# A recommendation tower: eleven one-hot tables, macros of 256 samples, ids by broadcast loads

### What does this kernel compute?

```python
e = jnp.stack([tbl_0[ids[:, 0]], tbl_1[ids[:, 1]], ..., tbl_26[ids[:, 26]]], axis=1)   # 2048 x 27 x 128
dot = jnp.einsum('bnd,bmd->bnm', e, e)
z = dot.reshape(2048, 27 * 27)[:, idx]            # the 351 pairs below the diagonal
h = jnp.concatenate([z, dense_ctx], axis=1)       # 2048 x 367
h = jnp.maximum(h @ W_top1 + b_top1, 0.0)         # 512
h = jnp.maximum(h @ W_top2 + b_top2, 0.0)         # 256
y = h @ W_top3
```

### What does the change do?

Eleven tables go through one-hot products instead of seven (nine of 1000 rows in 8 chunks, two of 1250 in 10), and 16 are gathered. The macros hold 256 samples, there are eight, and the program is unrolled. The ids of a one-hot table reach all partitions by a DMA that broadcasts a row of the transposed ids; they stay int32. One-hot chunks go into a ring of 16. `emb_t` holds 27 features to a sample instead of 32, and the rows of `W_top1` are given in the order in which the pairs now stand. The two late sides of the perceptron for the last macro are gone.

```diff
-    T = 4
+    T = 2
-    ONEHOT = [10, 15, 20, 11, 21, 18, 26]
-    BATCHES = [[0, 1, 2, 3], [5, 6, 7, 8], [12, 13, 16, 17], [22, 23, 24, 25], [4, 9, 14, 19]]
+ON_PE = [2, 5, 10, 11, 15, 18, 20, 21, 26, 1, 9]
+ON_POOL = [f for f in range(27) if f not in ON_PE]
+    RING = 16
+    NIDS = 4
+    PRO = ["U", "U", "R", "U", "R", "U", "U", "R", "U", "R", "U", "U", "R", "U", "R", "U", "U", "R", "R"]
+    HEAD = [("D", 0, 0), ("D", 0, 1), ("D", 1, 0), ("D", 1, 1)]
+    REST = ["U", ("T", 0), ("T", 1), "R", "U", ("T", 2), ("T", 3), "R", "U", ("T", 4), ("T", 5), "U", ("T", 6), "R",
+            "U", ("P", 0), ("P", 1), "U", ("P", 2), "R", "U", ("H", 0), ("H", 1), "R", "U", ("H", 2), ("H", 3), "R",
+            "U", ("G", 0), ("G", 1), "U", "R", ("S",), "U", "R"]
...
-        idsb = sb("idsb", [P, 2, HALF], fp16)
+        idsb = sb("idsb", [P, NIDS, MACRO], i32)
-        emb_t = sb("emb_t", [D, T, P, ROW], fp32)
+        emb_t = sb("emb_t", [D, MACRO, NF], fp32)
-        onehot = sb("onehot", [P, KT, HALF], f32r)
+        onehot = sb("onehot", [P, RING, MACRO], f32r)
...
+            def load_idsb(m, n):
+                u = NO * m + n
+                if u >= NIDS:
+                    sp.wait_ge(onehot_full, chunk((u - NIDS) // NO, (u - NIDS) % NO) + KTS[(u - NIDS) % NO])
+                sp.dma_start(idsb[0:RP, u % NIDS, :],
+                             ids_t[ON_PE[n]:ON_PE[n] + 1, MACRO * m:MACRO * (m + 1)].to_broadcast([RP, MACRO])
+                             ).then_inc(idsb_in[u % NIDS], 16)
...
         # gpsimd
-            with pool.Fori(1, NM * T // NS + 1) as opened:
-                for slot in range(NS):
-                    pool.wait_ge(tile_open[slot], opened)
+            for m in range(NM):
+                for t in range(T):
+                    for b in range(NB):
+                        wait(pool, rows_full, T * NB * (m - 1) + NB * t + b + 1 if m else 0)
+                        for n in range(4 * b, 4 * b + 4):
...
         # tensor
+            def onehot_unit(m, n):
+                use = USE[("U", m, n)]
+                bank = turned[use % 2]
+                wait(pe, turned_out, use - 1)
+                for k in range(KTS[n]):
+                    c = chunk(m, n) + k
+                    pe.wait_ge(onehot_full, c + 1)
+                    nc.tensor.matmul(bank[:, 0:MACRO], tab_hi[0:RP, CHUNK0[n] + k, :], onehot[0:RP, c % RING, :],
+                                     start=(k == 0), stop=False)
+                    nc.tensor.matmul(bank[:, 0:MACRO], tab_lo[0:RP, CHUNK0[n] + k, :], onehot[0:RP, c % RING, :],
+                                     start=False, stop=(k == KTS[n] - 1)).then_inc(onehot_used, 1)
+            def dots_bank(m, t, q):
                 if q == 0:
+                    pe.wait_ge(turned_out, max(USE[("U", m, NO - 1)], USE[("R", m, t, NB - 1)]) + 1)
+                wait(pe, dot_out[q], T * m + t)
                 for g in range(GB):
                     for s in range(S):
+                        r = t * P + (q * GB + g) * S + s
+                        last = nc.tensor.matmul(dot_ps[q][ROW * s:ROW * s + NJ, g * NJ:(g + 1) * NJ],
+                                                emb_t[:, r, 0:NJ], emb_t[:, r, 1:NF], start=True, stop=True)
...
         # vector
+                dve.wait_ge(idsb_in[u % NIDS], 16 * (u // NIDS + 1))
+                for k in range(KTS[n]):
+                    c = chunk(m, n) + k
+                    wait(dve, onehot_used, c - RING + 1)
+                    nc.vector.tensor_scalar(onehot[0:RP, c % RING, :], idsb[0:RP, u % NIDS, :],
+                                            rowid[KTS[n]][0:RP, k:k + 1], None, ALU.is_equal).then_inc(onehot_full, 1)
```

More of the change, by code:

```diff
@@ L43, in dlrm_tower @@
     ZC = [(c, min(P, KZ - c)) for c in range(0, KZ, P)]
-    ROW = 32
-    S = P // ROW
+    NZ = len(ZC)
+    S = 4
+    ROW = P // S
     GT = P // S
-    GB = 16
-    NQ = GT // GB
-    ONEHOT = [10, 15, 20, 11, 21, 18, 26]
[L52 to L55, removed]
-    BATCHES = [[0, 1, 2, 3], [5, 6, 7, 8], [12, 13, 16, 17], [22, 23, 24, 25], [4, 9, 14, 19]]
[L59 to L62, removed]
+    G = T * GT
+    NQ = 2
+    GB = GT // NQ
+    NP = len(ON_POOL)
+    NO = len(ON_PE)
+    NB = NP // 4
+    RP = 125
+    KTS = [tables[f].shape[0] // RP for f in ON_PE]
+    CHUNK0 = [sum(KTS[:n]) for n in range(NO + 1)]
+    NCH = CHUNK0[NO]
+    RING = 16
+    NIDS = 4
+    NRAW = 3
+    RAW = max(KTS) * D
     ZB = [list(range(j, min(j + 4, NJ))) for j in range(0, NJ, 4)]
+    NT = len(ZB)
     NTURN = [len(ZB[0::2]), len(ZB[1::2])]
@@ L67, in dlrm_tower @@
     H2C = H2 // P
[L68 to L176, removed]
@@ L179, in dlrm_tower @@
[L179 to L197, removed]
@@ new lines, in steps_of @@
+    def steps_of(order, m):
+        steps, u, r = [], 0, 0
+        for x in order:
+            if x == "U":
+                steps.append(("U", m + 1, u))
+                u += 1
+            elif x == "R":
+                steps.append(("R", m + 1, r // NB, r % NB))
+                r += 1
+            else:
+                steps.append((x[0], m) + x[1:])
+        return [x for x in steps if x[1] < NM]
+    STEPS = steps_of(PRO, -1)
+    for mm in range(NM):
+        STEPS += steps_of(HEAD + REST, mm)
@@ L204, in dlrm_tower @@
+    USE = {x: n for n, x in enumerate(x for x in STEPS if x[0] in "UR")}
+    HIDDEN = {"H": 0, "G": H1C, "S": H1C + H2C}
+    NU = H1C + H2C + 1
     ctx = ExitStack()
@@ L241, in dlrm_tower @@
[L241 to L244, removed]
-        W_COUNT = [16, 48, 64]
-        NRAW = 3
-        raw = [dots[0:RP, n * KT * D:(n + 1) * KT * D] for n in range(NRAW)]
+        raw_all = [work[:, n * RAW:(n + 1) * RAW] for n in range(NRAW)]
@@ new lines, in dlrm_tower @@
+        raw = [ap[0:RP, :] for ap in raw_all]
+        dots = work[:, 0:NJ * G].rearrange("p (j g) -> p j g", j=NJ)
+        z = work[0:G, NJ * G:NJ * G + S * KZ].rearrange("p (s k) -> p s k", s=S)
+        h2 = work[:, NJ * G + S * KZ:NJ * G + S * KZ + H2C * MACRO].rearrange("p (c n) -> p c n", c=H2C)
+        W_LAST = KZ - (NZ - 1) * P
+        w_raw = [raw_all[(NO + n) % NRAW] for n in range(3)]
+        w1_raw = w_raw[0][:, 0:(NZ - 1) * H1].rearrange("p (c h) -> p c h", c=NZ - 1)
+        w1_last = w_raw[1][0:W_LAST, 0:H1]
@@ L305, in dlrm_tower @@
[L305 to L313 removed]
+        pairs_full = sem("pairs_full")
@@ L357, in turned_dots_out, with hidden, pair_bank @@
-        def turned_dots_out(engine, copy, ph, m, step):
-            n = step[1]
-            engine.wait_ge(turn_full, len(ZB) * m + n + 1)
+            return (dots[:, :, g0:g0 + GB].rearrange("p j g -> p g j"),
+                    dot_ps[q][:, 0:GB * NJ].rearrange("p (g j) -> p g j", g=GB))
+        def hidden(step):
+            use = NU * step[1] + HIDDEN[step[0]] + (step[2] if len(step) > 2 else 0)
+            return h_ps[use % 2], use + 1
+        def pair_bank(c):
+            return z_ps[(NT + c) % 2]
@@ L362, in turned_dots_out @@
+        def turned_dots_out(engine, copy, m, n):
+            engine.wait_ge(turn_full, NT * m + n + 1)
             for q, j in enumerate(ZB[n]):
@@ new lines, in load_table @@
+            def load_table(n):
+                wait(sp, lo_done, n - NRAW + 1)
+                src = tables[ON_PE[n]].rearrange("(p k) d -> p (k d)", k=KTS[n])
+                for p0, p1 in ((0, RP // 16 * 16), (RP // 16 * 16, RP)):
+                    sp.dma_start(raw[n % NRAW][p0:p1, 0:KTS[n] * D], src[p0:p1, :]).then_inc(raw_in[n % NRAW], 16)
+            load_ids(0, 1, ids_in)
+            load_table(0)
+            load_idsb(0, 0)
+            load_table(1)
+            load_idsb(0, 1)
@@ new lines, in _ @@
+            load_table(2)
+            load_idsb(0, 2)
+            load_idsb(0, 3)
+            for n in range(NRAW, NO):
+                load_table(n)
+                if n == NRAW:
+                    load_ids(1, NM, ids_rest_in)
+                if n + 1 < NO:
+                    load_idsb(0, n + 1)
+            sp.wait_ge(lo_done, NO - 2)
+            sp.dma_start(w1_raw, w_top1[0:(NZ - 1) * P, :].rearrange("(c p) h -> p c h", p=P)).then_inc(w_raw_in[0], 16)
+            sp.wait_ge(lo_done, NO - 1)
@@ new lines, in send @@
+            def send(m):
+                sp.wait_ge(h_out, (H2C + 1) * (m + 1))
+                sp.dma_start(out.rearrange("(m r) o -> m o r", m=NM)[m], y[:, :]).then_inc(y_sent, 16)
+            for m in range(NM):
+                for n in range(NO):
+                    if m + 1 < NM:
+                        load_idsb(m + 1, n)
+                    if n == 1 and m == 0:
+                        dense(0)
+                    if n == 2 and m > 0:
+                        send(m - 1)
+                    if n == 8 and m + 1 < NM:
+                        dense(m + 1)
@@ L442, in _ @@
         @block.tensor
         def _(pe):
-            def spread_ids(ph, m, step):
-                u = step[1]
-                half, n = u // NO % 2, u % NO
-                if n == 0:
```

(218 more changed lines are left out.)

437 lines of the change are left out of this document (91 added, 346 removed).

### What does the profiler show before the change?

The page is one execution under the profiler, slowest core; times in us unless marked ns, Lnnn a source line. Parts: engine busy times, 40 slices in busy tenths (PEclk is TensorE's granted clock), DMA queues, the critical chain, the costliest instruction groups (busy, mean ns, idle before and its releaser), DMA issues.

```text
span 442.4 us, 14671 instructions
## 1 busy us (share of the span) xinstructions
PE 336.6 (76%) x6088; PEld 298.6 (67%) x6088; DVE 203.8 (46%) x632; ACT 186.9 (42%) x347; POOL 306.4 (69%) x326
## 2 busy tenths in 40 slices
PE   2878778765959878787875898988877766477796
PEld 2767668654848767686765788777776666266585
DVE  6999356351644444551553554642563630011240
ACT  3446254425252623636261272726262534215343
POOL 5777777777777777777777777777777777776000
PEclk9999898696997989999897699999898999559899
DMA  7651223221212122221122211222211222121000
GB/s 193 188 143 53 52 77 96 56 53 53 58 53 55 51 56 56 58 57 52 54 56 59 56 55 52 57 57 55 56 55 53 54 55 55 53 61 47 3 1 2
DMA packets 16075, 27.18 MB, mean 61 GB/s; under 512 B 9135, under 2 KB 9647, under 8 KB 16010
## 3 DMA queue, kind: packets, MB, share of 16 engines
q0 software_dynamic: 10240, 20.99, 17.5%
q1 hardware_dynamic: 5226, 5.23, 4.6%
q10 hardware_dynamic: 544, 0.00, 0.1%
HBM read 26.19 MB, written 0.01 MB: 59 GB/s over the span
## 4 chain that ended last, share of the span: by engine, by line
POOL 67%; issue 24%; PE 6%; DMA 1%; DVE 0%; POOLq 0%; ACT 0%
POOL emb L437 67%; PE dot_ps L500 1%; PE turned L538 1%; DMA emb<-in_tbl_dram,ids_now 1%; PE turned L540 1%; PE turned L539 1%; PE h_ps L574 1%; DMA ids_sb<-in_ids_dram 1%; PE z_ps L515 0%; PE z_ps L539 0%; PE z_ps L538 0%; PE h_ps L540 0%; PE h_ps L539 0%; PE h_ps L538 0%; PE z_ps L540 0%
## 5 line engine op out<-in xcount | busy, mean ns | idle before, releaser
L437 POOL DMA_INDIRECT emb<-in_tbl_dram,ids_now x320 | 305.8, 956 | 99.8 <-issue 97.2
L757 DVE TENSOR_SCALAR onehot<-idsb,rowid 125x256 fp32r<-125x256 f16 x448 | 143.9, 383 | 88.3 <-PE turned L473 85.7
L471 PE MATMUL turned<-onehot,tab_hi 125*128 125x256 f32 x448 | 131.8, 323 | 9.6 <-DVE onehot L757 7.7
L473 PE MATMUL turned<-onehot,tab_lo 125*128 125x256 f32 x448 | 124.9, 307 | 0.7 <-issue 0.7
L471 PEld LDWEIGHTS turned<-onehot,tab_hi 125*128 125x128 f32 x448 | 96.3, 215 | 16.3 <-issue 11.0
L652 ACT COPY emb_t<-turned 128x512 f32<-128x512 f32 x80 | 81.2, 1076 | 44.7 <-PE turned L484 44.3
L473 PEld LDWEIGHTS turned<-onehot,tab_lo 125*128 125x128 f32 x448 | 96.7, 216 | 1.1 <-issue 1.1
L484 PE MATMUL turned<-ident,emb 128*128 128x128 f32 x320 | 51.8, 295 | 49.0 <-DMA emb<-in_tbl_dram,ids_now 45.8
L500 PE MATMUL dot_ps<-emb_t 128*32 128x26 f32 x4096 | 58.7, 202 | 30.1 <-issue 24.5
L484 PEld LDWEIGHTS turned<-ident,emb 128*128 128x128 f32 x320 | 37.3, 149 | 59.0 <-DMA emb<-in_tbl_dram,ids_now 31.2
L500 PEld LDWEIGHTS dot_ps<-emb_t 128*32 128x32 f32 x4096 | 49.6, 117 | 40.2 <-issue 37.9
(11 more groups left out here) (75 smaller groups left out, 343.3 us busy)
## 6 DMA issues: line engine op xcount, KB each, us to landing
emb<-in_tbl_dram,ids_now POOLq DMA_INDIRECT x320, 2.5
dots<-in_tbl_dram SPq DMA_DIRECT2D x7, 448.0 KB
z<-in_W_top_dram SPq DMA_DIRECT2D x2, 512.0 KB
dots<-in_tbl_dram SPq DMA_DIRECT2D x7, 52.0 KB
z<-in_dense_ctx_dram SPq DMA_DIRECT2D x16, 8.0 KB
z<-in_W_top_dram SPq DMA_DIRECT2D x1, 222.0 KB
ids_sb<-in_ids_dram SPq DMA_DIRECT2D x1, 162.0 KB, 4.3
out_dram<-h SPq DMA_DIRECT2D x7, 1.0 KB
```

What stands on the lines that cost most here:

```text
L437: nc.gpsimd.indirect_dma_start(out=emb[:, slot, SLOT[f], :], out_offset=None, in_=tables[f], in_offset=bass.IndirectOffsetOnAxis(ap=ids_no ...
L471: nc.tensor.matmul(bank[:, 0:HALF], tab_hi[0:RP, n, k, :], onehot[0:RP, k, :], start=(k == 0), stop=False)
L473: nc.tensor.matmul(bank[:, 0:HALF], tab_lo[0:RP, n, k, :], onehot[0:RP, k, :], start=False, stop=(k == KT - 1)).then_inc(onehot_used, 1)
L757: nc.vector.tensor_scalar(onehot[0:RP, k, :], idsb[0:RP, u % 2, :], rowid[0:RP, k:k + 1], None, ALU.is_equal).then_inc(onehot_full, 1)
```

### How fast was the old version?

| | before |
|---|---|
| median of 3 runs | 444.71 us |
| the profiled execution | 444.31 us, its span 442.4 us |
| PE busy | 336.6 us (76%) |
| GpSimd (POOL) busy | 306.4 us (69%) |
| DVE busy | 203.8 us (46%) |
| ACT busy | 186.9 us (42%) |
| chain that ended last | 67% POOL gathers, 24% issue, 6% PE |
| mean granted clock of PE | 0.904 |

### Did it help?

The kernel now needs 6.2% more time.

The kernel takes 471.21 us in the median of 4 runs (469.05 to 473.46), against 443.65 us for the kernel before: a ratio of 1.062, 95% interval 1.054 to 1.070. The profiled execution took 469.05 us, its span is 467.2 us.

What follows compares the result with a forecast made beforehand. PE was to bound: 423 us of work, about 400 at a clock of 0.95 to 0.96, plus idle time of 21 (start), 10 (copies) and 14 (last chain), about 446 us; range 427 to 466.

Steps and rivals of the forecast that it cites:

- GpSimd leaves the end of the path: Gathers on GpSimd: 320 taking about 400 us fall to 256 taking 320 us, so they no longer bound.
- DVE stays below PE: One-hot comparisons on DVE: 288 of 0.383 us add 110 us, reaching about 310 us, below PE.
- The issue gaps in the dots, carried over at 24.5 us: PE's dot products: 24.5 us of issue gaps before the change, added to 336.6 us busy to make 361.
- PE's work divided by a clock of 0.95 to 0.96: PE in the whole kernel: a clock above the old mean of 0.90 turns 423 us into about 400.
- The prediction's 423 us: PE's work at the old clock: 361 with gaps, plus 69 one-hot, minus 13 and 8, plus 14 transposes.
- The start: first dots at 47 us, 21 us of idle PE: Kernel start: first dots wait for 32 gathers, to about 47 us, with only some 26 us of PE work.
- Waits for ScalarE's last copy, 10 us: Before the dots of each of eight macros: PE waits 1.3 us for ScalarE's last copy, 10 us.
- the bare chain at the end, 14 us: Last macro's MLP at the kernel's end: a bare chain, estimated at 14 us of idle time.
- The way it was said to end slower, 465 us: PE: clock stays at 0.90 and dots' issue gaps grow with unrolled code; about 465 us, no chance of its own.

Runs made afterwards that it cites:

- the dots spread out: Changed kernel with the last perceptron product groups of a macro moved between the next macro's banks of dots: 459.67 us, ratio 1.032 to the kernel before.

### Why was the prediction wrong?

The prediction was 446 us, no change to speak of, with a range up to 466; 471.2 us were measured. The main cause of the slower kernel is that the bound passed from GpSimd to PE, and PE, with four more tables and with its dots in one stretch, is slower than GpSimd was. In the dots PE runs out of instructions. They come in blocks of 256, no two blocks less than 3.4 us apart, and the dots use one up in 1.3 to 2.1 us; all 24 stops, 42.9 us, end 1.25 to 1.60 us after a packet of the instruction queue has ended.

Before, GpSimd needed 40 gathers at 1.25 us, 50 us, for 256 samples, and it never paused between 4.1 and 407.1 us, so PE's stops hid behind it but for the last 1.7 us. After, the first dots of a macro follow those of the last by 52.9 us in the mean ((430.75 - 60.41) / 7), while GpSimd needs only 32 gathers at 1.35 us (1.05 and 0.30 of issue), 43 us. In the macro at 168 us the dots take 13.1 us, with 7.4 us of running matmuls; in the rest PE stands without instructions. The stops between the first and the last macro's dots are 36.7 us, 5.2 for each of the seven steps of 52.9; without them it would be 47.7 us, an estimate from these numbers, below the 50 of before. With half of the dot matmuls left out, 29 us of busy time, the kernel took 411.3 us, 58 to 60 us less. With all of them kept but at half the columns it took 474.9 us, nothing less.

- **GpSimd leaves the end of the path.** Right: it has no share in the chain that ended last, where it had 67%, and PE's wait of 45.8 us for gathered rows is gone.
- **DVE stays below PE.** Right: 285.4 us busy (about 310 were forecast), and past the start PE hardly waits for it.
- **The issue gaps in the dots, carried over at 24.5 us.** This is the step that failed. They are 42.9 us. The sum took them as a property of the 4096 records, which did not change. They depend on how many instructions stand in a row. The old order had 256 records in a row, with one stop in most rows; the new one has 512, with two to four stops of 0.8 to 2.8 us in each of eight macros. With seven tables as before, but in the new structure, they were 49.4 us. With parts of the perceptron between the banks they were 26.7 us, in the same unrolled code. So unrolled code, which the prediction named, does not by itself make them 42.9 us; the old order unrolled, or the new one in a loop, was not run, so a part of it is not excluded.
- **PE's work divided by a clock of 0.95 to 0.96, because PE would be busier: 22 us won.** Wrong twice. The mean clock was 0.909, since it falls to half in or behind the dots of every macro, for 3.4 to 10.2 us. And the division itself gives too much. The prediction's 423 us at 0.904, less the gaps, taken to 0.955, leave about 377 us of busy time; 390.0 were measured, 13 us more. But with the dots spread out, at a mean clock of 0.955, PE was still busy for 387.9 us. A mean clock also counts time in which PE stands idle, and over the whole trace a record of the dots took 0.015 us at half clock against 0.013 at full. So with the clock where the prediction had it only some 2 of the 13 us went, and the other 11 are not shown to be the clock's. At the old clock the work was priced about right: 398.5 us forecast, 390.0 measured.
- **The start: first dots at 47 us, 21 us of idle PE.** The time was wrong, the idle time right: first dots at 60.4 us, of which PE was busy 39.4. With the loads of six tables left out the dots came at 51.6 us and the kernel took 464.5 us, 6.8 less. The sum priced the gathers and left out the loads of the tables. They move 196 GB/s in this stretch with the DMA engines 79% busy, and their queue also waits 11.7 us for buffers that DVE has to free; which of the two holds them was not separated.
- **Waits for ScalarE's last copy, 10 us; the bare chain at the end, 14 us.** Too large. The first are 0.3 us in each of seven macros, 2.2 in all. The last 38 us hold 13.3 us of idle PE, of which 6.2 are the dots' own stops. The span then adds up as 390.0 busy, 42.9 of stops, 21.0 at the start, 2.2 for the copies, 6.8 at the end and 4.0 in small waits between: 467. Against the forecast that is some 32 us lost in the gaps and the busy time and 15 won back in these two terms.
- **The way it was said to end slower, 465 us: the clock stays at 0.90 and the gaps grow.** Both happened, and the time comes near 471 in part by luck. Its own sum without the clock's 22 us is 468 (423, 21, 10 and 14), over the top of its range, before anything is added for gaps that grow. They grew by 18 us, and the 15 us won back above nearly made up for that. The prediction treated the growth as a chance, though the list of steps showed four banks in a row where there had been two.

How the 27.6 us divide: with seven tables by one-hot products and 20 by gathers, all else changed, the kernel took 456.0 us. So 12.4 us come with the new structure and 15.2 more with the four tables. That split holds for this order of taking the parts back; with another bound, another order could give other shares. Where GpSimd bounds, about half of the 12.4 us are slower gathers (0.977 us against 0.956, over 320 of them) and about half the time behind the last gather (41.3 us against 35.4), in which PE's stops are 8.2 us against 1.7. The later start, 57.1 us against 44.7 to the first dots, has no part in them, as the gathers never pause.

### What carries over to other kernels?

A gap of an engine that is not the bound has no price yet: before work is moved to it, its "issue" gaps must be priced as if they bound, and by the length of the stretch in which they stand. A mean clock is no divisor for an engine's busy time: it rose from 0.909 to 0.955 with the dots spread out, and PE was busy for 387.9 us in place of 390.0. Count the instructions of small matmuls, not their columns: 256 instructions of the dots run in 1.3 to 2.1 us, and the next 256 came 3.4 to 4.1 us after the last (once 4.7). So long runs of them want long matmuls between, enough to fill that time; 1.1 to 1.4 us of them behind each bank took 16 of the 42.9 us of stops out of the dots. To relieve the engine that bounds is worth nothing if the one that takes over the work then needs more time for the same samples, as 52.9 us stood against 50 here.

### What did the runs show of the hardware?

- PE's instructions came in blocks of 256: 52 packets of 16 KB for 13280 matmuls and weight loads, 48 for 12256 with seven tables, 36 for 9184 with half of the dots. The kernel before, whose middle is a loop, moved 52 for 12176, more than the 47.6 of the division; why was not pursued.
- Packets of the instruction queue took about 1.0 us each and started at least 3.3 us apart in every run. Where the dots ran out of instructions, PE went on 1.25 to 1.60 us after a packet had ended, and the next packet mostly started 1.0 to 1.7 us behind that. The restarts of a macro lay 3.4 to 4.1 us apart, once 4.7; in the last macro, with no gather left, it was 3.6 and 3.7 us.
- Matmuls of 26 columns and of 13 take about the same time in a burst: 128 records in 1.3 to 2.1 us with either. At half the granted clock such a record took 0.015 us, at full 0.013.
- The granted clock fell to 0.50 in the stretch of dots at 168 us, behind 6 us in which PE was busy for less than half of the time, and was full again 3.2 us after the one-hot products began. PE's first products, at 9.1 us, follow each other in 0.21 us, and from 14.1 us on in 0.12. The Trainium skill, in "TensorE: Matmul & The Clock Gate", Part 1, holds that the slow level is the default and that activity releases it; the trace agrees with these two readings.
- A gather took 1.05 us in the mean after the change against 0.96 before, and 0.98 with seven tables in the new structure. Why was not pursued.
